# A graph network's edge sort on one NeuronCore: pad records in 25 transfers of four, edge directions made step by step, first positions two buckets ahead

## The chip, the core and the metric

The kernel runs on one NeuronCore of a Trainium2 chip. The core has five engines that work side by side, each through its own queue of instructions in order: TensorE (PE, matrix products; PEld is its loading of weights), VectorE (DVE), ScalarE (ACT), GpSimd (POOL, here above all the issuer of indirect DMAs) and SyncE (SP, which issues plain DMAs). They wait for each other through semaphores. The metric is the device time of one execution in microseconds; lower is better.

## The reference, cut to what matters

The input is a graph of 12,500 nodes with 16 features and 400,000 edges (`src`, `dst`), each edge with a vector of 3 numbers, 48 attributes and 8 more attributes. Two layers of a message network are applied; all sums over edges go to the node `src`:

```python
edge_index = jnp.stack([src, dst])
h = jnp.maximum(_layernorm(x, axis=-1), 0.0)
# layer 0: two passes over the edges, each with its own two-layer edge network
rhat = edge_vec / (jnp.linalg.norm(edge_vec, axis=-1, keepdims=True) + 1e-12)
sh1 = rhat * float(np.sqrt(3.0))
h_edge = jax.nn.relu(edge_attr @ w1 + b1)      # 48 -> 48, per edge
w = h_edge @ w2 + b2                            # 48 -> 320, per edge
msg_s = jnp.einsum('ei,eij->ej', node_attr[dst], wa) * inv
msg_v = jnp.einsum('ei,eij,ec->ejc', node_attr[dst], wb, sh1) * inv
out = _seg_mean(msg, src, N)                    # mean over the edges of a src node
# ... then a second pass with v0, s0 and rhat, and layer 1 with edge_attr_8
```

What the change touches is `rhat`, the unit direction of every edge, and the work that puts the edges in the order of their source node.

## The kernel before

The kernel first sorts the edges into 100 buckets of 125 nodes each (`B` = 100, `LOCAL` = 125), and then runs three passes over the sorted edges. A bucket's edges fill whole units of 128 records; a record is 157 fp32 numbers (628 bytes: the parts of both hidden layers of the edge networks, 8 attributes, the direction, the local node number and `dst`). What is left of a bucket's last unit is filled with pad records. Only the sort is touched by the change. An edge sits at a partition p and a column c of a grid of 128 x 3125 (`C` = 3125). The sort has two blocks, each closed by a barrier of all engines.

**The block `prep`** (L241 to L496). DVE works out the bucket number of each edge. Then comes the count: for each of the 100 buckets DVE makes a 0/1 mask of 128 x 3125 (`eq`, L431 and L441, four buffers) and PE sums it over the partitions with 7 matmuls (L324). DVE may run four masks ahead of PE, by the semaphores `eq_ready` and `eq_used`. Between the masks DVE does thirteen pieces of other work from the list `between`, one piece after every seven or eight masks: eleven pieces make `rhat` for all edges (squares L400, sums L409, the root on ACT at L305, L416, four reciprocals L420, three products L423), two (`table_a`, `table_b`) are the layer norm of `x`. After the count DVE turns counts into starting places: a scan (L448), short steps on 100 numbers, the places of the pads (`pad_to`, L479 to L483), and the bases of each column (L488 to L495). POOL makes constants, waits for `pad_to`, and issues the first 20 of the 100 indirect DMAs that write pads (`write_pads`, L206): each writes 128 pad records, one per partition. A plain DMA from SP (L254) has filled the tail of the array before.

**The block `place`** (L499 to L766). POOL issues the other 80 pad DMAs, waits for all of them (`pads_out`), and then scatters the records: 125 steps of 25 columns, 25 indirect DMAs (L646) in each step, each with 128 records. The record buffer `rec` has two halves, for even and odd steps; ACT may fill a half once its scatter of two steps before has landed (`scattered`, L602). For its record an edge needs its position `pos`. Positions come per chunk of columns (`chunks`: 250, 250, 500 five times, 100, 25): for each bucket DVE compares (L711), PE makes three matmuls (L662 to L665) into one of two PSUM banks, 6 and 7, and DVE copies the result under the mask (L721). The comparison of the next bucket is made before the copy of this one. Chunk 0 (steps 0 to 9) is done ahead of all steps by a loop over 100 buckets (L741); the positions of each later chunk are made during the steps of the chunk before (`ahead`, L569): 10 buckets per step in chunks 0 and 1 (2 per batch), 5 per step after that, and 25 per step in steps 120 to 123.

Each step has 5 batches (k = 0 to 4) of 5 columns: PE transposes attributes (L683), ACT copies them (L618), PE multiplies (L699), ACT takes Relu (L628, `h1_ready`), DVE splits the result into three bf16 parts (L753, L759, L763, `h3_ready`). POOL starts to scatter a step when all five batches are done. At the head of a step ACT copies the small fields, the direction among them (L607), into the record.

Nothing plans the order: every engine's order is that of the code, and the waits between them are those named above.

## Time and profile before

| | us |
|---|---|
| median of three runs | 16753.28 |
| lowest, highest run | 16750.88, 16777.1 |
| time of the profiled execution | 16756.94 |
| span of the core in it | 16755.2 |

| engine | busy in the whole span |
|---|---|
| PE | 13477.0 us, 80% |
| POOL | 12025.6 us, 72% |
| DVE | 9808.7 us, 59% |
| ACT | 8197.6 us, 49% |

The profile has one row for each group of instructions (line, engine, operation, output and input, count, time). Its span runs from the first to the last instruction; the execution's own time is 1.74 us longer. In the profile's time `prep` lasts from 0 to about 302 us, `place` from 302 to 4481 us, and the three passes over the sorted edges, which the change does not touch, fill the rest. Busy shares of the whole span say little about the first 4481 us: there the rows have to be read stage by stage.

### The profile page before, as it was taken

How to read it: one execution, taken by the hardware profiler on the slowest of the kernel's cores; microseconds unless marked ns; L12 is line 12 of the kernel's file. 1: busy time of each engine (PE TensorE's matmuls, PEld its weight loads, DVE VectorE, ACT ScalarE, POOL GpSimd, SP SyncE). 2: the span in 40 equal slices, each digit the busy share in tenths (PEclk: the TensorE clock that was granted, in tenths of full speed). 3: DMA queues.
4: the chain of work that ended last, by engine and by line, in shares of the span. 5: the costliest groups of instructions: out<-in, count | busy, mean ns of one | idle time of the engine just before them, and what ended most of it. 6: DMA issues, size and time to landing. Idle time of an engine off the chain costs nothing. (4 is left out here: it accounts for less than half of the span.)

```text
span 16755.2 us, 297044 instructions
## 1 busy us (share of the span) xinstructions
PE 13477.0 (80%) x76916; PEld 10094.0 (60%) x76916; DVE 9808.7 (59%) x19803; ACT 8197.6 (49%) x24807; POOL 12025.6 (72%) x12553
## 2 busy tenths in 40 slices
PE   5777777765699999999979999999997677777777
PEld 3555555555466666666657666666664666666664
DVE  7554444443466666666656666666664555555554
ACT  0222222222266666666646666666664555555552
POOL 3777777777677777777757777777774777777772
PEclk7555555555567777677666766767766777777776
DMA  1222222222233333333342333333334222222222
GB/s 43 81 84 86 86 86 86 87 86 86 65 59 77 62 73 77 61 75 77 59 66 53 63 60 56 63 58 58 63 56 62 65 75 70 70 75 75 70 70 40
DMA packets 1974307, 1157.76 MB, mean 69 GB/s; under 512 B 1672562, under 2 KB 1845076, under 8 KB 1967288
## 3 DMA queue, kind: packets, MB, share of 16 engines
q1 hardware_dynamic: 1521964, 637.14, 15.8%
q0 software_dynamic: 452144, 518.19, 15.1%
q8 instruction: 98, 1.61, 0.0%
q14 instruction: 101, 0.83, 0.0%
HBM read 761.53 MB, written 392.54 MB: 69 GB/s over the span
## 5 line engine op out<-in xcount | busy, mean ns | idle before, releaser
L1047 POOL DMA_INDIRECT xs_c<-table,at_c x6464 | 6115.3, 946 | 2132.9 <-issue 1874.1
L1124 PE MATMUL ps<-w_part_c,hid_c 97*128 97x320 bf16 x19392 | 4296.3, 393 | 558.4 <-DVE prod_c L1172 549.3
L646 POOL DMA_INDIRECT rec_sorted<-rec,to x3125 | 3031.8, 970 | 1046.1 <-issue 945.2
L1124 PEld LDWEIGHTS ps<-w_part_c,hid_c 97*128 97x128 bf16 x19392 | 2335.0, 125 | 1963.6 <-DVE prod_c L1172 623.0
L1172 DVE TENSOR_TENSOR prod_c<-ps,xs_c 128x640 f32<-128x640 f32 x3232 | 2527.1, 819 | 1613.5 <-DMA xs_c<-table,at_c 1148.7
L1471 POOL DMA_INDIRECT ys<-table,at x2828 | 2737.0, 968 | 865.8 <-issue 814.4
L1136 PEld LDWEIGHTS ps<-msg_c,owns_c 128*128 128x128 f32 x12928 | 2207.7, 252 | 456.2 <-DVE msg_c L1187 221.5
L1180 DVE TENSOR_REDUCE msg_c<-prod_c 128x40 f32<-128x640 f32 (+1 forms) x3232 | 2479.4, 809 | 0.0
L1136 PE MATMUL ps<-msg_c,owns_c 128*128 128x29 f32 (+1 forms) x12928 | 2135.1, 307 | 195.9 <-DVE msg_c L1187 128.7
L699 PE MATMUL ps<-w1s,attr_t 49*128 49x96 f32 x6250 | 1511.7, 425 | 886.9 <-ACT attr_t L618 883.1
L699 PEld LDWEIGHTS ps<-w1s,attr_t 49*128 49x128 f32 x6250 | 1363.1, 323 | 1284.6 <-ACT attr_t L618 1155.0
L1088 ACT ACTIVATE away_c<-iota_p,comp_c 128x128 f32<-128x128 f32 x6464 | 2044.3, 389 | 0.0
L1551 PE MATMUL ps<-h_parts,mask 128*128 128x208 bf16 x9696 | 1368.2, 320 | 614.8 <-DVE mask L1652 614.8
L1082 ACT ACTIVATE hid_c<-ps 96x1024 bf16<-96x1024 bf16 x1616 | 1633.0, 1011 | 191.1 <-PE ps L1112 190.8
L1073 ACT ACTIVATE comp_c<-recs_c 128x52 f32<-128x52 f32 x1616 | 400.0, 248 | 2620.2 <-DVE msg_c L1180 1250.0
L1551 PEld LDWEIGHTS ps<-h_parts,mask 128*128 128x128 bf16 x9696 | 1163.2, 125 | 749.3 <-DVE mask L1652 467.4
L753 DVE SCALAR_TENSOR_TENSOR rest<-ps,rec 128x240 f32<-128x240 f32 x1250 | 451.0, 402 | 1926.3 <-ACT rec L628 1926.3
L1628 DVE TENSOR_TENSOR prod<-ys,comp 128x384 f32<-128x384 f32 (+1 forms) x808 | 506.7, 627 | 1484.0 <-DMA ys<-table,at 1483.6
L1112 PE MATMUL ps<-ident_b,recs_c 128*96 128x128 bf16 x12928 | 1293.5, 258 | 98.2 <-DMA recs_c<-rec_sorted 98.2
L628 ACT ACTIVATE rec<-ps 128x240 bf16<-128x240 f32 x1250 | 395.2, 368 | 1880.9 <-PE ps L699 1880.9
L1567 PE MATMUL ps<-msg,owns 128*128 128x16 f32 x6464 | 916.7, 281 | 422.3 <-ACT sums_sb L1528 422.3
L1567 PEld LDWEIGHTS ps<-msg,owns 128*128 128x128 f32 x6464 | 885.2, 216 | 526.5 <-issue 408.2
(266 smaller groups left out, 14886.4 us busy)
## 6 DMA issues: line engine op xcount, KB each, us to landing
recs_c<-rec_sorted SPq DMA_DIRECT2D x1616, 170.0 KB
xs_c<-table,at_c POOLq DMA_INDIRECT x6464
in<-in_ea SPq DMA_DIRECT2D x125, 600.0 KB
rec_sorted<-rec,to POOLq DMA_INDIRECT x3125
part<-sums SPq DMA_DIRECT2D x48, 1024.0 KB
sums<-sums_c SPq DMA_DIRECT2D x808, 58.0 KB
ys<-table,at POOLq DMA_INDIRECT x2828
part<-sums SPq DMA_DIRECT2D x48, 928.0 KB
```

Of the source, the lines that this page charges most:

```text
L646: nc.gpsimd.indirect_dma_start(out=rec_rows, out_offset=bass.IndirectOffsetOnAxis(ap=to[:, s, k:k + 1], axis=0), in_=rec[:, s, k, :], in_o ...
L699: last = nc.tensor.matmul(ps[:, 4 + half, t * 2 * HID:(t + 1) * 2 * HID], attr_t[:, half, t * P:(t + 1) * P], w1s[:, :, :].rearrange("k l ...
L1047: nc.gpsimd.indirect_dma_start(out=xs[:, slot, t, :], out_offset=None, in_=tab_d, in_offset=bass.IndirectOffsetOnAxis(ap=at[:, slot, t:t + ...
L1082: nc.scalar.activation(hid[0:2 * HID, half].rearrange("k t w e -> k (t w e)"), ps[0:2 * HID, half, :].bitcast(BF16), ACT.Copy).then_inc(hi ...
L1088: last = nc.scalar.activation(away[:, half, t, :], iota_p[:, :], ACT.Square, bias=comp[:, n[1], t, C_NLO:C_NLO + 1])
L1124: last = nc.tensor.matmul(ps[:, 2 + t, 0:320], hid[:, n[1] % 2, t, part // 2, :], w_part[:, part, :], start=(part == 0), stop=(part == 2))
L1136: last = nc.tensor.matmul(ps[:, 6, u * F:(u + 1) * F], owns[:, half, t, :], msg[:, half, t, M - F:], start=(j == 0), stop=(j == UNIT - 1))
L1172: nc.vector.tensor_tensor(prod[:, q], ps[:, 2 + 2 * q:4 + 2 * q, 0:320].rearrange("p t (j i) -> p t j i", i=I), xs[:, slot, 2 * q:2 * q + ...
L1180: last = nc.vector.tensor_reduce(msg[:, half, 2 * q:2 * q + 2, 0:J], prod[:, q], AX.X, ALU.add)
L1471: nc.gpsimd.indirect_dma_start(out=ys[:, slot % Y, t, :], out_offset=None, in_=tab_d, in_offset=bass.IndirectOffsetOnAxis(ap=at[:, slot, t ...
L1551: last = nc.tensor.matmul(ps_rows[:, j, :], mask[:, k, j * P:(j + 1) * P], tab[:, part, k].rearrange("p c f -> p (c f)"), start=(k == 0 an ...
L1567: last = nc.tensor.matmul(ps[:, 6 + slot % 2, u * NS:(u + 1) * NS], owns[:, slot % 4, t, :], msg[:, slot % 4, t, :], start=(j == 0), stop= ...
```

## The change

Four things are done.

1. **Pads.** A pad DMA now writes four records in a row per partition (`PADS` = 4, 2512 bytes), so 25 DMAs write what 100 did. All stand in the block `place`, none in `prep`; the wait for the tail's fill moves with them. The tail that SP fills is 3 x 128 records longer. `pad_to` is 128 x 25; four small copies (32 x 75) pick each quarter's buckets before it is worked out, and three one-column additions ahead of the count shift `order`.
2. **Directions.** The eleven pieces on `rhat` leave the count; `between` holds nothing, `table_a`, `table_b`. In each of the 125 steps DVE now makes squares and their sums at the head of the step (`length`), ACT takes the root of 25 columns in batch k = 1, and DVE adds, inverts and multiplies in batch k = 3 (`direction`), straight into the record. ACT's copy of the direction goes.
3. **First positions.** In the loop over the 100 buckets of chunk 0 the comparison runs two buckets ahead, with four mask buffers and four PSUM banks (6, 7, 4, 5) in place of two. The positions made during the steps stay one ahead.
4. The loop of PE over those buckets takes four per round in place of two.

```diff
+    PADS = 4
+    LAST = G * GU * UNIT * P - E - B * UNIT * P + P + (PADS - 1) * P
...
+            def write_pads(d):
                 nc.gpsimd.indirect_dma_start(
+                    out=rec_d.rearrange("g u (q j) f -> (g u q) (j f)", j=PADS),
+                    out_offset=bass.IndirectOffsetOnAxis(ap=pad_to[:, d:d + 1], axis=0),
...
-                    pool.wait_ge(fill_out, 16)
-                    pool.wait_ge(pads_placed, 1)
-                    for b in range(pads_early):
-                        write_pads(b)
...
-                    nc.scalar.activation(f1[:, :], f0[:, :], ACT.Sqrt).then_inc(rt_ready, 1)
...
+                    for k in range(1, PADS):
+                        of = order[k * P // PADS:(k + 1) * P // PADS, :]
+                        nc.vector.tensor_scalar(of, of, float(-k * P // PADS), None, ALU.add)
...
-                    between = [directions_a, lambda: directions_b(1), lambda: directions_b(2), directions_c,
-                               lambda: directions_d(0), lambda: directions_d(1), lambda: directions_d(2),
-                               lambda: directions_d(3), lambda: directions_e(0), lambda: directions_e(1),
-                               lambda: directions_e(2), table_a, table_b]
+                    between = [lambda: None, table_a, table_b]
...
+                    for k in range(PADS):
+                        rows_of = slice(k * P // PADS, (k + 1) * P // PADS)
+                        last = nc.vector.tensor_copy(ends_of[rows_of, :, :], ends_bc[rows_of, :, :]
+                                                     .rearrange("p e (d k) -> p e d k", k=PADS)[:, :, :, k])
...
-                        nc.scalar.activation(small[:, :, C_RHAT:C_RHAT + 3], rhat[:, cols, :], ACT.Copy)
...
+                            if k == 1:
+                                act.wait_ge(norm_asked, st + 1)
+                                nc.scalar.activation(root[:, :], norm[:, :], ACT.Sqrt).then_inc(norm_ready, 1)
...
-                    for b in range(pads_early, B):
-                        write_pads(b)
-                    pool.wait_ge(pads_out, 16 * B)
+                    pool.wait_ge(fill_out, 16)
+                    for d in range(B // PADS):
+                        write_pads(d)
+                    pool.wait_ge(pads_out, 16 * (B // PADS))
...
                     compare(0, 0, 0)
-                    with dve.Fori(0, B // 2) as i:
-                        for s in range(2):
-                            position(0, 2 * i + s, s)
+                    compare(0, 1, 1)
+                    w = chunks[0]
+                    with dve.Fori(0, B // 4) as i:
+                        for s in range(4):
+                            b = 4 * i + s
+                            dve.wait_ge(copied, b)
+                            compare(0, b + 2, (s + 2) % 4)
+                            dve.wait_ge(table_ready, b + 1)
+                            dve.sem_inc(dve_turn, 1)
+                            nc.vector.copy_predicated(pos[:, 0:w], eq[:, s, 0:w].bitcast(U16),
+                                                      ps[:, BANKS[s], 0:w]).then_inc(copied, 1)
+                    dve.wait_ge(v_in, 16)
+
+                    def length(st):
+
+                        v = rhat[:, bass.ds(st * STEP, STEP), :]
+                        nc.vector.tensor_tensor(squares[:, :, :], v, v, ALU.mult).then_inc(dir_link, 1)
+                        dve.wait_ge(dir_link, 4 * st + 1)
+                        nc.vector.tensor_reduce(norm[:, :], squares[:, :, :], AX.X, ALU.add).then_inc(norm_asked, 1)
+
+                    def direction(st, s):
+
+                        dve.wait_ge(norm_ready, st + 1)
+                        nc.vector.tensor_scalar(norm[:, :], root[:, :], 1e-12, None, ALU.add).then_inc(dir_link, 1)
+                        dve.wait_ge(dir_link, 4 * st + 2)
+                        nc.vector.reciprocal(norm[:, :], norm[:, :]).then_inc(dir_link, 1)
+                        dve.wait_ge(dir_link, 4 * st + 3)
+                        nc.vector.tensor_tensor(rec[:, s, :, SMALL + C_RHAT:SMALL + C_RHAT + 3], rhat[:, bass.ds(st * STEP, STEP), :],
+                                                norm[:, :].unsqueeze(2).to_broadcast([P, STEP, 3]), ALU.mult)\
+                          .then_inc(dir_link, 1)
...
+                        length(st)
...
                             dve.wait_ge(h1_ready, m + 1)
+                            if k == 3:
+                                direction(st, s)
```

How the instructions move is shown at three places. First DVE in the count, in the block `prep`; `eq<-bucket,iota_p` is the mask of a bucket, L400 and L409 before make the squared length of the edge vectors (line numbers of the changed kernel differ). Before:

```order
L431 TENSOR_SCALAR eq<-bucket,iota_p 128x3125 x4
L400 TENSOR_TENSOR f<-rhat 128x3125
L438 UNCONDITIONAL_BRANCH
L441 TENSOR_SCALAR eq<-bucket,iota_p 128x3125 x4
L438 REGISTER_ALU
L438 COMPARE_AND_BRANCH
L400 TENSOR_TENSOR f<-rhat 128x3125
L409 TENSOR_TENSOR f<-f 128x3125
```

Now, from the first four masks to the end of the first loop (this loop makes 32 masks in 8 rounds) and to the layer norm behind it:

```order
L399 TENSOR_SCALAR eq<-bucket,iota_p 128x3125 x4
L406 UNCONDITIONAL_BRANCH
...
L409 TENSOR_SCALAR eq<-bucket,iota_p 128x3125
L406 REGISTER_ALU
L406 COMPARE_AND_BRANCH
L174 TENSOR_REDUCE lnv<-x_sb 100x125
L175 TENSOR_SCALAR lnv<-lnv 100x125
L176 TENSOR_TENSOR h_sb<-x_sb,lnv 100x2000
```

Between the masks stood a long fp32 pass after every seven or eight of them; now 36 masks stand ahead of the first other work.

Second, POOL from the last constant of `prep` to the first scatters. L213 is the barrier between the blocks. Before:

```order
L293 AFFINE_SELECT spread<-ones_b 100x12800
L207 DMA rec_sorted<-pad,pad_to 413696x157 x20
L213 UNCONDITIONAL_BRANCH
L632 UNCONDITIONAL_BRANCH
L207 DMA rec_sorted<-pad,pad_to 413696x157 x80
L646 DMA rec_sorted<-rec,to 413696x157 x50
```

Now:

```order
L294 AFFINE_SELECT spread<-ones_b 100x12800
L213 UNCONDITIONAL_BRANCH
L612 UNCONDITIONAL_BRANCH
L207 DMA rec_sorted<-pad,pad_to 103424x628 x25
L627 DMA rec_sorted<-rec,to 413696x157 x50
```

The 20 pad DMAs ahead of the barrier and the 80 behind it have become 25 behind it.

Third, DVE in batch k = 3 of a step of chunk 0; `rest`, `rec` are the split into parts. Before:

```order
L711 TENSOR_SCALAR eq<-bucket,iota_p 128x250
L721 COPY_PREDICATED pos<-eq,ps 128x250
L753 SCALAR_TENSOR_TENSOR rest<-ps,rec 128x240 x2
L759 CAST rec<-rest 128x5x48 x2
L763 TENSOR_TENSOR rec<-rest,rec 128x5x48 x2
```

Now, and with the head of a step behind the batch k = 4 of the step before:

```order
L702 COPY_PREDICATED pos<-eq,ps 128x250
L745 TENSOR_SCALAR norm<-root 128x25
L747 RECIPROCAL norm<-norm 128x25
L749 TENSOR_TENSOR rec<-rhat,norm 128x25x3
L765 SCALAR_TENSOR_TENSOR rest<-ps,rec 128x240 x2
L771 CAST rec<-rest 128x5x48 x2
...
L775 TENSOR_TENSOR rec<-rest,rec 128x5x48 x2
L738 TENSOR_TENSOR squares<-rhat 128x75
L740 TENSOR_REDUCE norm<-squares 128x25
L692 TENSOR_SCALAR eq<-bucket,iota_p 128x250
```

Two short instructions stand ahead of the first comparison of a step, three ahead of the split of batch 3. On ACT the order has one table load, ahead of the first Sqrt, before and now.

## Rows read from the trace of the kernel before

**Rows 1.** Busy time by stretch: PE, PEld, DVE, ACT, POOL; clock, DMA share, GB/s.

```profile
770.00:1107.00 337.00, 274.37 (x1035) 165.68 (x1034) 202.51 (x492) 70.86 (x193) 243.56 (x250) 0.58 0.26 81
1107.00:4254.00 3147.00, 2284.94 (x8922) 1621.86 (x8922) 1462.76 (x3973) 721.82 (x1980) 2392.80 (x2476) 0.53 0.27 86
4254.00:4481.00 227.00, 117.79 (x650) 93.69 (x650) 99.75 (x343) 36.42 (x100) 150.13 (x150) 0.50 0.20 63
```

**Rows 2.** The reciprocals' group, 47 to 235 us: busy, mean ns, idle before.

```profile
L420 DVE RECIPROCAL f<-f 128x781 f32<-128x781 f32 (+1 forms) x4 | 20.1, 5030 | 0.0
```

**Rows 3.** Timeline, PE in the count: start, duration, idle before it.

```profile
49.05 7.13 PE L324 MATMUL ps<-eq,pick 128*100 128x448 bf16 x28 [22.39 <-DVE eq L431]
...
165.49 10.89 PE L324 MATMUL ps<-eq,pick 128*100 128x448 bf16 x56 [1.55 <-DVE eq L441]
...
208.02 13.19 PE L324 MATMUL ps<-eq,pick 128*100 128x448 bf16 x56 [6.83 <-DVE eq L441]
223.16 10.89 PE L324 MATMUL ps<-eq,pick 128*100 128x448 bf16 x56 [1.96 <-DVE eq L441]
```

**Rows 4.** Timeline, DVE and POOL around the barrier.

```profile
267.18 3.86 POOL L207 DMA_INDIRECT rec_sorted<-pad,pad_to  x1 [0.30 <-issue]
...
275.51 3.42 DVE L495 SCALAR_TENSOR_TENSOR base_lo<-f 100x3125 f16<-100x3125 f32 x1
...
297.77 0.96 POOL L207 DMA_INDIRECT rec_sorted<-pad,pad_to  x1 [0.30 <-issue]
301.56 1.12 DVE L707 MEMSET attr_t<- 49x1280 f32 x1 [22.63 <-PEq L213]
```

**Rows 5.** Timeline, the first positions and the first step.

```profile
377.44 0.29 DVE L711 TENSOR_SCALAR eq<-bucket,iota_p 128x250 bf16<-128x250 bf16 x1
377.64 0.44 DVE L721 COPY_PREDICATED pos<-eq,ps 128x250 f32<-128x250 uint16 x1
378.23 0.29 DVE L711 TENSOR_SCALAR eq<-bucket,iota_p 128x250 bf16<-128x250 bf16 x1
378.81 0.43 DVE L721 COPY_PREDICATED pos<-eq,ps 128x250 f32<-128x250 uint16 x1 [0.29 <-PE ps L665]
...
401.71 0.39 ACT L606 ACTIVATE rec<-in 128x200 f32<-128x200 f32 x1 [194.86 <-DVE pos L721]
```

**Rows 6.** POOL: pads by group in 302 to 402 us, and the first scatter.

```profile
L207 POOL DMA_INDIRECT rec_sorted<-pad,pad_to x79 | 76.7, 970 | 26.9 <-issue 23.8 <-POOLq L213 3.2
...
433.62 0.96 POOL L646 DMA_INDIRECT rec_sorted<-rec,to  x1 [30.03 <-DVE rec L763]
```

**Rows 7.** Timeline, DVE and PE in a batch of chunk 1.

```profile
897.20 0.34 DVE L711 TENSOR_SCALAR eq<-bucket,iota_p 128x500 bf16<-128x500 bf16 x1
897.69 0.58 PE L662 MATMUL ps<-eq,tri_b 128*128 128x500 bf16 x1 [1.98 <-DVE eq L711]
```

**Rows 8.** Short operations, timeline: DVE and ACT.

```profile
0.83 1.28 ACT L305 ACT_TABLE_LOAD   x1 [0.83 <-PEq L1818]
216.96 0.93 DVE L182 RECIPROCAL lnv<-lnv 100x125 f32<-100x125 f32 x1
257.87 0.26 DVE L481 TENSOR_TENSOR pad_f<-pad_f,spare 128x100 f32<-128x100 f32 x1
258.16 0.26 DVE L482 TENSOR_TENSOR pad_f<-pad_f,ends_bc 128x100 f32<-128x100 f32 x1
```

**Rows 9.** Step ends: timeline; waits in 1200 to 4200 us; timeline again.

```profile
499.16 0.39 ACT L606 ACTIVATE rec<-in 128x200 f32<-128x200 f32 x1 [1.94 <-DMA rec_sorted<-rec,to]
500.30 0.99 POOL L646 DMA_INDIRECT rec_sorted<-rec,to  x1 [2.63 <-DVE rec L763]
...
POOL rec_sorted L646 <- DVE rec L763: 1.2, 4, 0.3
...
2022.21 0.73 DVE L763 TENSOR_TENSOR rec<-rest,rec 128x240 bf16<-128x240 f32 x2
2029.59 0.38 ACT L606 ACTIVATE rec<-in 128x200 f32<-128x200 f32 x1 [8.92 <-DMA rec_sorted<-rec,to]
```

84 lines of the change are left out of this document (34 added, 50 removed).

## The prediction

> **What bounds the kernel now.** I read the table of stretches first, cut at the places where the sort changes its manner of work [rows 1]. The passes from 4481 us on get the same records in the same order, so only what moves the end of the sort moves the end of the kernel. In the long stretch from 1107 to 4254 us POOL is busy 2392.80 us of 3147, and its idle time is the 0.30 us of issue behind each DMA: 100 steps take about 31.5 us each, which is 25 DMAs by 1.26. POOL sets the pace there. The waits of that stretch say the same: POOL waited for DVE four times, 1.2 us in all [rows 9]. Before it lie three parts in which POOL isn't the bound: the count in `prep`, the first positions, and the steps of chunks 0 and 1, where a step takes 33.7 us (337.00 by ten; POOL is busy 243.56 of it) [rows 1]. In the last stretch, 4254 to 4481 us, POOL is busy 150.13 of 227, in four steps that make 25 buckets' positions each.
>
> So the time of the kernel is the time of the first scatter (433.62 us [rows 6]), plus what the steps of chunks 0, 1 and 7 take above POOL's pace, plus constants. An earlier first scatter comes through to the end in full; an extra microsecond on DVE in a step counts only where DVE is in the loop that sets the step.
>
> **The count.** With nothing between masks DVE needs under 1 us for a mask and PE more: eight masks of 7 matmuls took 10.89 us, 1.34 apart once the overlap of the last is taken off [rows 3]. PE becomes the bound of the count. The new sum: the first matmul at 49.05 plus 0.45 (three one-column additions at 0.15, an estimate from the short steps [rows 8]); 100 masks by 1.34 = 134.0; the first four masks slow as now, 7.13 against 4 by 1.34, so 1.8; the layer norm's first part stands after 36 masks as it stands now after a run, and costs PE its idle 6.83 and a slow restart (13.19 against 10.89, 2.3), 9.1 in all; its second part 1.96 [rows 3]. Sum 196.4, against the end of the last matmuls at 223.16 + 10.89 = 234.05: **37.6 us earlier**. The pieces that go held DVE much longer (the four reciprocals alone 20.1 [rows 2]), but a part of that lay under PE's work, so I go by PE. Bounds: 30, if each of the two bodies of loop costs PE another gap as small pieces do now (1.55 [rows 3]), and 39, if the second part of the layer norm hides.
>
> **Pads and the barrier.** Now DVE ends its last pass of `prep` at 275.51 + 3.42 = 278.93, and the barrier waits for POOL's twentieth pad, 297.77 + 0.96 = 298.73; DVE goes on 2.83 us later, at 301.56 [rows 4]. Without pads in `prep` DVE's end is the last: **19.8 us earlier**. The four copies add 0.8 and the five short steps on 25 columns in place of 100 save 0.5 (estimates from 0.29 us from one step's start to the next [rows 8]): 0.3 later.
>
> Behind the barrier POOL has 25 pad DMAs. A row of four times the length is not in the trace. By the count of rows a DMA costs the same, 0.97 + 0.30 us [rows 6], and the last is issued 32 us behind the barrier; if the cost went by bytes, 3.9 + 0.3 us and 104. The first scatter stands 433.62 - 301.56 = 132 us behind the barrier, and with what the next parts save and add still 115. Both ends lie inside it, so I take nothing for the pads: their cover is the first positions and the first step. From 4.5 us a piece on they would be late.
>
> The trace shows what stretches such a DMA: beside the long fp32 passes of DVE one took 3.86 us, later ones 0.96 [rows 4]. The Trainium skill ("SBUF — State Buffer", section "SBUF: two separate sides") says that VectorE in a two-port mode holds GpSimd off their shared ports, so that descriptors cannot be written until it is done. By that rule the new pads gain too, since short operations stand beside them; it changes nothing in the sum, but it is a warning for the short fp32 operations put into each step, and is priced as a rival below.
>
> **First positions.** A bucket takes (401.71 - 301.56) / 100 = 1.0 us with its start-up. DVE alone could go faster: comparison to copy 0.20, copy to next comparison 0.59 (377.44, 377.64, 378.23), but then the copy at 378.81 waits 0.29 for PE [rows 5]. With the comparison a bucket earlier PE has 0.79 us more for the same work, and the wait should go. 100 by (0.98 - 0.80) = **18 us**. Bounds: 5, if PE's three matmuls and the semaphores take the wait's place, and 19.
>
> **The directions in the steps.** Five short DVE operations. None of their shapes is in the trace; the nearest are 100 columns at 0.26, 0.29 from start to start, and a reciprocal of 125 columns at 0.93 [rows 8], which for 25 columns gives 0.3 (what each column adds is about 0.0064 by the 5030 ns for 781 [rows 2]). I take `length` as 0.5 (0.25 each) and `direction` as 0.8 (0.2 + 0.3 + 0.3). On ACT a copy goes and a Sqrt comes behind `h1_ready`, where ACT waits for PE anyway: 0.1 earlier at the head, nothing more.
>
> - From step 20 to 119 the whole is hidden. DVE ends a step at 2022.94; ACT may fill the next when the scatter before has landed, at 2029.59. A landing comes 1.5 us behind POOL's end of a step (500.30 - 2.63 = 497.67, ACT at 499.16), so POOL took up that step at about 2028.1: 5 us of slack against 1.3 [rows 9].
> - Chunk 1 (ten steps): here PE waits 1.98 us for the second comparison, and starts 0.49 after it [rows 7]. DVE's split, its comparison, PE's matmuls and ACT's Relu form one loop, and what is put into DVE's part comes out in the step. Full price 1.3 by ten = 13; some of it lies in ACT's wait for the scatter. I take 10 (5 to 13).
> - Chunk 0 (ten steps): the same loop, but every other step begins with a wait for the buffer, behind which `length` hides. I take 3 (0 to 13).
> - Steps 120 to 123: four by 1.1, so 4.4. First step: its directions, 1.1.
> - POOL's own pace: a DMA averages 2392.80 / 2476 = 0.966 us against 0.96 at least [rows 1, 4], 0.15 us a step for the 40 DVE operations now in it. Five more would be 0.02 a step, 2 us in all.
>
> The Trainium skill ("ScalarE: Activation LUTs", section "Table sets: the hidden batching unit") advises batching ScalarE's functions by table set; a Sqrt between Relu and Copy in every step goes against it if they lay in different sets. The trace has one table load of 1.28 us [rows 8], and Sqrt, Copy and Relu all follow it. The same page says that cheap functions are in every set, so I price no load; two a step would cost 2.6 us, hidden from step 20 on and some 60 us elsewhere.
>
> **The sum.** -37.6 + 0.3 - 19.8 - 18 + 1.1 + 3 + 10 + 4.4 + 2 = **-54.6 us**. The profiled execution took 16756.94 us (span 16755.2), 3.7 above the median of the runs; it becomes 16702.3, and the median 16753.3 becomes 16698.7. I give 16699.
>
> **Rivals.**
>
> 1. *The steps cost double.* Each new operation waits for the one before through a semaphore and some read a register first; if `length` and `direction` together take 2.6 us or more, chunks 0, 1 and 7 take 36 in place of 18.5: gain 37, time 16716; at 3 us each and both chunks in full, 24 steps give 72 and the gain is all but gone. For it: PE's waits in the loop [rows 7]. Against it: short steps follow each other in 0.29 us with such waits [rows 8]. 13 in 100.
> 2. *The first positions gain little.* PE's chain of matmuls becomes the bound at once, or the count gets gaps: 5 in place of 18, 30 in place of 37.6. Gain 34, time 16719. For it: DVE's wait for PE is 0.29 at every other bucket only, so something near PE's rate is already reached. Against it: DVE and PE run one after the other there. 12 in 100.
> 3. *The short operations hold POOL off* (slower than before). If each new one kept POOL from writing descriptors for its own duration, a step would grow by 1.3 us, 100 steps by 130 and the kernel to 16753 - 55 + 130 = 16828. It decides from 0.55 us a step on. For it: 3.86 us beside long passes [rows 4]. Against it: the 40 operations of a step, fp32 ones too, cost POOL 0.15 us together [rows 1]. 4 in 100.
> 4. *Four-record pads are dear:* beyond 4.5 us a piece the first scatter waits for them; at 6 us it comes 37 us later, time 16736. Against it: nothing in the rows goes by bytes. 3 in 100.
>
> Forecast 66 in 100, the rest something unnamed. A measurement of this kernel can tell about 0.2%, 33.5 us, from no change: faster means below 16719.8. The forecast and most of rival 1 are faster, rival 2 falls about on the bound, rival 4 and the dear end of rival 1 are the same, rival 3 is slower: 0.79, 0.17, 0.04. Range: the best bounds together (39, 20, 19, steps 8) give a gain of 70, 16683; rivals 1 and 2 together give 17, 16736, and I stop at 25, 16728, which leaves under 2 in 10 outside.
>
> **What would show it.** In the changed profile: the last count matmul near 197 us, with PE idle once for about 7 us; no POOL DMA between the constants and the barrier; DVE's first instruction of `place` near 244 us; 25 pads at 1.0 to 1.3 us each; the loop of first positions 80 us long without waits for PE; the first scatter near 360 us; steps of chunk 1 at 34.7 us; from chunk 2 on 31.7 and POOL's mean at 0.97. It would be wrong if a step from 20 on grew at all, if PE's clock fell during the denser count (10.89 us for 56 matmuls of 448 columns is the 2.4 GHz level, but the rows show no busy stretch longer than eight masks [rows 3]), or if the wait for PE stayed in the first positions.

## The result, and the profile after

| | before | after |
|---|---|---|
| median, us | 16773.42 (11 runs) | 16730.2 (11 runs) |
| lowest and highest run | 16750.88, 16779.93 | 16706.68, 16734.85 |
| time of the profiled execution | 16756.94 | 16706.68 |
| span | 16755.2 | 16705.0 |

The ratio is 0.9974, 95% interval 0.9965 to 0.9983: 43 us faster by the medians, 50.2 by the two profiled spans. The forecast was a gain of 54.6 and a time of 16699 (16683 to 16728). The gain is within its bounds, the time is not: 16730.2 lies above the range. The gain is 0.26%, small but clear of the interval.

The changed kernel by stages (columns as in [rows 1]; the cuts are the first scatter, the starts of steps 10, 20 and 119, and the last scatter):

```profile
357.97:698.42 340.45, 248.57 (x1050) 173.49 (x1050) 189.58 (x552) 72.72 (x200) 241.80 (x251) 0.52 0.26 81
698.42:1039.78 341.36, 270.98 (x1035) 162.19 (x1035) 213.56 (x542) 70.59 (x194) 243.84 (x251) 0.59 0.26 80
1039.78:4197.74 3157.96, 2285.54 (x8922) 1624.85 (x8922) 1557.14 (x4468) 717.46 (x1980) 2403.88 (x2475) 0.52 0.27 86
4197.74:4432.25 234.51, 117.86 (x650) 93.89 (x650) 104.78 (x366) 36.62 (x100) 149.87 (x149) 0.50 0.19 61
```

The kernel before, cut at the same steps (433.62, 770.28, 1107.55, 4254.22, 4480.51), has 336.7, 337.3, 3146.7 and 226.3 us [rows 1].

The lead at the first scatter is 433.62 - 357.97 = 75.65 us. Chunk 0 gives back 3.8, chunk 1 4.1, steps 20 to 119 11.3, steps 119 to the end 8.2. 48.3 reach the end of the sort, and the passes, which nothing touches, were 2 us shorter. "Steps 20 to 119" here and below runs from the start of step 20 to the start of step 119: 99 steps, 2475 scatter DMAs. In it POOL is busy some 11 us longer with the same DMAs (2403.88 against 2392.80 [rows 1], where one DMA more lies across the cut).

The count, in the changed kernel's timeline of PE (start, us, then the group; the bracket is the idle time before it and what ended it):

```profile
50.14 49.75 PE L318 MATMUL ps<-eq,pick 128*100 128x448 bf16 x252 [24.30 <-DVE eq L399]
106.72 45.09 PE L318 MATMUL ps<-eq,pick 128*100 128x448 bf16 x224 [6.83 <-DVE eq L409]
154.18 44.62 PE L318 MATMUL ps<-eq,pick 128*100 128x448 bf16 x224 [2.37 <-DVE eq L409]
198.64 1.48 PE L322 MATMUL ps<-zb 128*100 128x448 bf16 x7
```

The 24.30 us are the wait for the first mask (22.39 before [rows 3]). In the count PE is idle 6.83 and 2.37 us, and three stretches of 45 to 50 us stay at the 2.4 GHz level (139.46 us for 700 matmuls, 1.39 for the seven of a mask; the granted clock from 50 to 198 us is 0.95). They end at 198.80, against 234.05 before [rows 3]: 35.2 us earlier.

DVE around the barrier and in the first positions, and then POOL, both of the changed kernel:

```profile
240.90 3.42 DVE L468 SCALAR_TENSOR_TENSOR base_lo<-f 100x3125 f16<-100x3125 f32 x1
245.14 1.12 DVE L688 MEMSET attr_t<- 49x1280 f32 x1 [0.82 <-PEq L213]
248.02 0.29 DVE L692 TENSOR_SCALAR eq<-bucket,iota_p 128x250 bf16<-128x250 bf16 x1 [0.15 <-DVE pos L731]
248.22 0.43 DVE L731 COPY_PREDICATED pos<-eq,ps 128x250 f32<-128x250 uint16 x1
248.80 0.29 DVE L692 TENSOR_SCALAR eq<-bucket,iota_p 128x250 bf16<-128x250 bf16 x1
249.00 0.43 DVE L731 COPY_PREDICATED pos<-eq,ps 128x250 f32<-128x250 uint16 x1
...
245.62 1.79 POOL L207 DMA_INDIRECT rec_sorted<-pad,pad_to  x1 [229.39 <-POOLq L213]
247.71 0.97 POOL L207 DMA_INDIRECT rec_sorted<-pad,pad_to  x1 [0.31 <-issue]
248.99 0.96 POOL L207 DMA_INDIRECT rec_sorted<-pad,pad_to  x1 [0.30 <-issue]
357.97 0.96 POOL L627 DMA_INDIRECT rec_sorted<-rec,to  x1 [80.19 <-DVE rec L775]
```

DVE opens the second block at 245.14, 0.82 us behind its last pass, in place of 301.56 [rows 4]. From copy to copy of the first positions it is 0.78 us (248.22 to 249.00), and behind the first, which waits 0.70 us, no copy waits for PE, as the one at 378.81 did before [rows 5]; ACT's first copy of a step comes at 325.74 in place of 401.71. A pad DMA of four records costs POOL 0.96 + 0.30 us (the first one 1.79), as one of a single record did [rows 6], and the last is issued at 276.81, 81 us before the first scatter.

### The profile page after: what moved, and what is told of

Read it like the earlier page. It is cut to its first block and busy times, and to the rows that moved or that the text cites. A ratio compares the mean times of both kernels' runs of the same rounds, so it can differ in the third digit from the quotient of the medians.

```text
span 16705.0 us, 298104 instructions
## 1 busy us (share of the span) xinstructions
PE 13471.8 (81%) x76916; PEld 10097.5 (60%) x76916; DVE 9883.8 (59%) x20423; ACT 8193.5 (49%) x24806; POOL 11943.0 (71%) x12478
```

## Experiments

All stage times below are of one profiled execution each, with the same cuts. Four kernels ran beside each other on a chip in each of three sets. "Long" counts scatter DMAs of 1.02 us and more in steps 20 to 119; PEclk is the share of TensorE's full clock that was granted. dirs_back, dirs_twice, pads_of_one, one_ahead, length_only, direction_only and length_late were executed once each, so their times as a whole are not compared.

| kernel | first scatter | chunk 0 | chunk 1 (PEclk) | steps 20-119 | 119 to end | rest of span | long |
|---|---|---|---|---|---|---|---|
| before | 433.6 | 336.7 | 337.3 (0.58) | 3146.7 | 226.3 | 12274.7 | 113 |
| after | 358.0 | 340.4 | 341.4 (0.59) | 3158.0 | 234.5 | 12272.8 | 201 |
| dirs_back | 393.4 | 335.4 | 338.0 (0.58) | 3145.0 | 226.8 | 12322.3 | 93 |
| dirs_twice | 359.9 | 346.5 | 368.1 (0.54) | 3160.7 | 239.2 | 12315.0 | 264 |
| pads_of_one | 374.6 | 338.9 | 338.8 (0.60) | 3159.2 | 234.2 | 12325.7 | 221 |
| one_ahead | 379.4 | 340.6 | 352.3 (0.55) | 3158.7 | 233.5 | 12323.1 | 222 |
| table_pieces | 345.3 | 340.8 | 352.5 (0.54) | 3160.3 | 231.3 | 12291.8 | 228 |
| part_in_count | 345.2 | 335.6 | 341.8 (0.56) | 3159.4 | 227.0 | 12293.4 | 218 |
| length_only | 357.4 | 333.8 | 337.9 (0.58) | 3146.8 | 230.9 | 12291.0 | 111 |
| direction_only | 357.8 | 340.1 | 338.9 (0.59) | 3160.8 | 230.6 | 12286.8 | 220 |
| length_late | 359.1 | 338.6 | 340.6 (0.58) | 3156.7 | 232.4 | 12292.4 | 202 |
| moved | 359.8 | 339.5 | 348.6 (0.54) | 3162.1 | 232.9 | 12291.1 | 195 |
| part_moved | 345.2 | 336.3 | 338.7 (0.58) | 3161.8 | 227.0 | 12296.7 | 198 |
| after_again | 358.3 | 341.0 | 350.2 (0.55) | 3158.1 | 235.1 | 12286.1 | 200 |

**dirs_back.** The eleven pieces on `rhat` go back into the count, the two parts per step go. On ACT the copy of the direction comes back and the root per step goes.

```diff
-                    between = [lambda: None, table_a, table_b]
+                    between = [directions_a, ..., lambda: directions_e(2), table_a, table_b]
...
-                        length(st)
...
-                            if k == 3:
-                                direction(st, s)
```

> The directions go back into the count (eleven long DVE pieces there, none in the steps); pads of four and the comparison two ahead stay. Theory A (the five short DVE operations lengthen POOL's DMAs while it sets the pace): the 99 steps from the 20th to the 119th take 3147 us, as before the change, not 3158 as after it. Rival B (that difference of 11 us is drift between executions, or comes from the pads): 3158 again. Both: the steps of chunks 0 and 1 give back 8 us, steps 119 to 123 give back 8 us, and the count ends at 235 us, 36 later than in the changed kernel. Sum by A: 36 - 27 = 9 us slower than the changed kernel in the profile; by B 20.

The first scatter comes at 393.4, 35.5 us later; chunks 0 and 1 take 673.4 (8.4 less), steps 20 to 119 3145.0, the end 226.8 (7.7 less). So the 11.3 us of the long stretch belong to the directions in the steps, together with what they change on ACT. The last scatter comes at 4438.6 us, only 6.3 us later than in the changed kernel: of the 35.5 us that the count won by this part of the change, 29.2 came back in the steps.

**dirs_twice.** Each of the five DVE operations is made twice in a step, in a chain.

```diff
-                        dve.wait_ge(dir_link, 4 * st + 1)
+                        dve.wait_ge(dir_link, 9 * st + 1)
+                        nc.vector.tensor_reduce(norm[:, :], squares[:, :, :], AX.X, ALU.add).then_inc(dir_link, 1)
+                        dve.wait_ge(dir_link, 9 * st + 2)
+                        nc.vector.tensor_tensor(squares[:, :, :], v, v, ALU.mult).then_inc(dir_link, 1)
...
```

> Each of the five short DVE operations is done twice in each step (nine link signals in place of four). Theory A: the price of the steps doubles in every stage: steps 20 to 119 take 3158 + 11 = 3169 us, chunks 0 and 1 another 8 us, steps 119 to 123 another 8, the whole 27 us more than the changed kernel. Rival B (the 11 us of steps 20 to 119 are drift): 3147 to 3158 there, the whole 16 more. Rival C (a limit of slack: the chain of a step grows by 1.3 us to about 2.6 of 5): nothing further in steps 20 to 119 beyond A.

Steps 20 to 119 grow by 2.7 us, not by another 11. So there is no fixed price per operation: something else than the amount of work decides. Chunk 1 grows by 26.7, far above its 8: TensorE's granted clock is 0.54 in it, and 0.59 in the kernel it is compared with.

**pads_of_one.** Pads of single records, all 100 DMAs behind the barrier.

```diff
-    PADS = 4
+    PADS = 1
```

> The changed kernel with one record per pad row again: 100 pad DMAs, all behind the barrier. If the cover is as I worked it out (first scatter 112 us behind the barrier): POOL issues the last pad 126 us behind it, so the first scatter waits for pads and comes near 374 us, 16 us later than in the changed kernel, and the end as much. Rival (pads would also be hidden as hundred, the barrier alone made the gain): first scatter at 358. The barrier still opens at 245 us by both.

```profile
371.12 0.96 POOL L207 DMA_INDIRECT rec_sorted<-pad,pad_to  x1 [0.30 <-issue]
374.60 0.95 POOL L627 DMA_INDIRECT rec_sorted<-rec,to  x1 [2.52 <-DMA rec_sorted<-pad,pad_to]
```

In this kernel's timeline of POOL the first scatter waits for the last pad's landing, at 374.60, 16.6 us later than with pads of four. In the changed kernel that wait is not there: the pads are hidden, and the four-record DMAs are what hides them.

**one_ahead.** The first positions look one bucket ahead again, with two banks; the loops of DVE and PE are back at two buckets per round with it.

```diff
-                    with dve.Fori(0, B // 4) as i:
-                        for s in range(4):
...
+                    with dve.Fori(0, B // 2) as i:
+                        for s in range(2):
+                            position(0, 2 * i + s, s)
```

> The changed kernel with the comparison one bucket ahead in the first positions, two mask buffers and two banks. If the wait for PE is what that part of the change took away: the first positions take 98 us in place of 79, the first scatter comes near 376 us, the end 18 later. Rival (the clock or the four-per-round loop made it quicker): under 8 us later.

The first scatter comes at 379.4, 21.4 us later (18 were forecast). DVE's wait for PE is back in the timeline of DVE of this kernel:

```profile
300.55 0.44 DVE L702 COPY_PREDICATED pos<-eq,ps 128x250 f32<-128x250 uint16 x1
301.14 0.29 DVE L692 TENSOR_SCALAR eq<-bucket,iota_p 128x250 bf16<-128x250 bf16 x1
301.71 0.44 DVE L702 COPY_PREDICATED pos<-eq,ps 128x250 f32<-128x250 uint16 x1 [0.28 <-PE ps L646]
```

**table_pieces.** The layer norm's two blocks become seven.

```diff
-                    between = [lambda: None, table_a, table_b]
+                    between = [lambda: None, t_1, t_2, t_3, t_4, t_5, t_6, t_7]
```

> The changed kernel with one edit: the layer norm that stands in the count as two long blocks is cut into seven pieces, one after each of the first seven bodies of masks. In the changed kernel PE idles 24.30 us before the first long stretch of masks and 6.83 and 2.37 us before the next two. Theory A (PE idles because one block of DVE work is longer than the masks that PE still has): with pieces of a few us PE idles less, the first scatter comes 9 to 11 us before the 358 us of the changed kernel, at 347 to 349, and the time is 0.06% below it, a ratio to the kernel before of 0.9968. Theory B (the work on DVE is the same, and DVE is the bound of the first third of the count): the count ends within 2 us of now, first scatter 356 to 360, ratio 0.9974. Everything behind the first scatter stays: chunks 0 and 1 682 us, steps 20 to 119 3158 us, steps 119 to 123 234 us.

```profile
50.14 135.37 PE L318 MATMUL ps<-eq,pick 128*100 128x448 bf16 x700 [22.31 <-DVE eq L416]
185.35 1.48 PE L322 MATMUL ps<-zb 128*100 128x448 bf16 x7
```

PE makes all 700 matmuls of the count in one stretch; what it had waited between masks is gone, and the first scatter comes 12.7 us earlier. (The 24.30 us that the expectation names lie ahead of the first mask; here they are 22.31.) Time 16705.99 us, ratio 0.9965 (0.9952 to 0.9979), with chunk 1 in its longer form.

**part_in_count.** As table_pieces, and the directions of the first 500 columns and of the last 125 are made in short pieces in the count; only chunks 2 to 6 make them per step.

```diff
+    EARLY, LATE = chunks[0] + chunks[1], sum(chunks[:7])
...
+                    between = [lambda: None] + pieces
...
-                        length(st)
+                        if in_steps(n):
+                            length(st)
```

> The layer norm in pieces as in the other kernel of this set, and the edge directions of the first 500 columns (chunks 0 and 1) and of the last 125 (steps 120 to 124) made once, within the count, in short pieces; only chunks 2 to 6 make them per step. Theory A (an operation in a step costs where DVE is in the loop that sets the step, and 625 columns in the count cost a fifth of the 36 us that 3125 cost there): chunks 0 and 1 take 673 us as with all directions in the count (682 in the changed kernel), steps 119 to 123 take 227 us (234.5), the count ends 5 to 8 us later than with the layer norm in pieces alone, the first scatter at 352 to 356 us; net some 10 us better than that kernel and 20 better than the changed kernel, ratio to the kernel before 0.9962. Steps 20 to 119 about 3155 (twenty of the hundred have no short operations any more or fewer). Theory B (what is taken out of the steps comes back in the count): first scatter at 362 or later, ratio 0.9974 or above.

```profile
50.15 136.36 PE L326 MATMUL ps<-eq,pick 128*100 128x448 bf16 x700 [24.35 <-DVE eq L460]
```

In the timeline of PE the count is one stretch again. The added pieces cost the count 1.0 us (136.36 against 135.37): DVE has room between the masks as long as no piece is long. The first scatter stands at 345.2, better than the 352 to 356 expected; chunk 0 and the end take within 1.1 us what they took before the change. Time 16695.93 us, ratio 0.9959 (0.9945 to 0.9972).

**length_only.** The three operations in batch k = 3 are left out, and ACT's copy of the (raw) vector is back.

```diff
+                        nc.scalar.activation(small[:, :, C_RHAT:C_RHAT + 3], rhat[:, cols, :], ACT.Copy)
...
-                            if k == 3:
-                                direction(st, s)
```

> The changed kernel without its second part per step: the squares and their sum stay at the head of a step and ACT's Sqrt stays, the three operations behind them (add, reciprocal, product) are left out, and ACT copies the raw vector into the record, so the directions are not normalised. Steps 20 to 119 took 3146.7 us before and 3158.0 after, by longer DMA instructions of POOL. Theory A (the two operations at the head of a step push the comparisons and the rest of DVE's work against POOL's DMAs): nearly all of the 11.3 us stays, 3156 to 3159 us, 180 or more DMAs of 1.02 us and more. Theory B (each added operation takes its share, two of five): 3151 us, some 150 such DMAs. Theory C (the part behind k = 3 does it): 3147 us, about 113.

**direction_only.** The squares, their sum and the root are left out; the root is a constant.

```diff
-                                act.wait_ge(norm_asked, st + 1)
-                                nc.scalar.activation(root[:, :], norm[:, :], ACT.Sqrt).then_inc(norm_ready, 1)
...
-                        length(st)
```

> The changed kernel without its first part per step: the squares, their sum and ACT's Sqrt are left out, the root is a constant 1, and only the add, the reciprocal and the product stay before the fourth split of a step, so the directions are not normalised. Theory A (the operations at the head do it): steps 20 to 119 take 3146 to 3149 us, about 113 DMAs of 1.02 us and more. Theory B (each of the five takes its share, three of five): 3153.5 us, some 165. Theory C (the part behind k = 3 does it): 3158 us, about 200.

The groups of POOL's scatters in steps 20 to 119 (count, then busy time and mean ns, then idle time and what ended it), of the kernel before:

```profile
L646 POOL DMA_INDIRECT rec_sorted<-rec,to x2476 | 2393.5, 967 | 754.4 <-issue 752.6 <-DVE rec L763 1.8
```

of the changed kernel:

```profile
L627 POOL DMA_INDIRECT rec_sorted<-rec,to x2475 | 2403.9, 971 | 754.1 <-issue 743.1 <-DVE rec L775 11.0
```

of length_only:

```profile
L628 POOL DMA_INDIRECT rec_sorted<-rec,to x2475 | 2392.6, 967 | 754.1 <-issue 752.6 <-DVE rec L774 1.5
```

and of direction_only:

```profile
L624 POOL DMA_INDIRECT rec_sorted<-rec,to x2475 | 2406.7, 972 | 754.1 <-issue 744.4 <-DVE rec L772 9.7
```

The idle time is the same 754 us in all; a wait for DVE, where one is named, is as long as the issue gap that it replaces. The difference is in the DMAs' own time. The two operations at the head cost nothing (3146.8 us, 111 long), and the kernel with the three others and without ACT's copy has all of it (3160.8, 220 long). My theory A, the head of the step, falls, and so does B. C fits, but the two kernels differ in ACT's copy too, which comes back to this below.

What do the three do? For each of the 25 DMAs of a step I summed what it took above 0.96 us, over steps 20 to 118 (POOL's instructions, by their place in the step):

| place in the step | 7th | 11th | 15th | 18th | 19th | 21st | 22nd | all |
|---|---|---|---|---|---|---|---|---|
| before | 4.7 | 5.4 | 2.0 | 4.4 | 0.1 | 0.0 | 0.0 | 17.9 |
| length_only | 4.3 | 4.9 | 1.9 | 5.1 | 0.1 | 0.0 | 0.1 | 17.8 |
| direction_only | 11.9 | 2.4 | 0.5 | 0.0 | 6.8 | 9.2 | 0.2 | 31.8 |
| after | 11.7 | 2.3 | 0.5 | 0.0 | 3.8 | 8.4 | 0.1 | 27.8 |
| moved | 11.7 | 2.5 | 0.7 | 10.8 | 0.3 | 0.0 | 4.4 | 33.0 |

Only a few places of a step carry nearly all of it (in the changed kernel the 7th DMA is long in 77 of the 99 steps, the 21st in 57, the 19th in 53): it is a matter of when DVE's work meets them.

**length_late.**

```diff
-                        length(st)
                         for k in range(per):
...
+                            if k == 0:
+                                length(st)
```

> The changed kernel with one edit: the squares and their sum stand behind the first position of a step, in place of ahead of it; the other three stay ahead of the fourth split. All the runs so far show one pattern: a DMA instruction of POOL is longer than 0.96 us only when a comparison starts from 0.1 to 0.3 us (then by the offset less 0.05) or from 0.37 to 0.6 us (by the offset less 0.37) behind its start, and which DMAs of a step these are hangs on where DVE's work stands in the step. Theory A (phase alone decides): the fifth comparison comes 0.6 us earlier, at 26.0 us in the step, some 0.5 us behind the start of the 21st DMA, as with the second part alone; steps 20 to 119 take 3160 us (3158.0 in the changed kernel, 3146.7 before), the 7th, 19th and 21st DMA of a step are the long ones. Theory B (the added operations themselves hold POOL off, wherever they stand): 3158 us, with the long ones where they were.

3156.7 us, with the 7th, 19th and 21st long (11.3, 4.3 and 8.0). That tells little: A had said 3160 and B 3158.

**moved.** As length_late, and:

```diff
-                            if k == 3:
+                            if k == 4:
                                 direction(st, s)
```

> The changed kernel with the same operations at other places: the squares and their sum behind the first position of a step, the add, reciprocal and product ahead of the fifth split in place of the fourth. Theory A (phase alone decides): the fourth comparison is back at 22.3 us in a step, 0.65 us behind the start of the 18th DMA, and the fifth at 26.1, 0.7 behind the 21st, both behind the stretch of a DMA in which a comparison lengthens it; only the 7th stays long. Steps 20 to 119 take 3144 to 3150 us (3158.0 in the changed kernel), the sum of DMA time above 0.96 us falls from 28 to 15 to 20 us, and the kernel is 8 to 14 us faster than the changed one: ratio to the kernel before 0.9968 where the changed kernel has 0.9974. Theory B (the five operations hold POOL off, wherever they stand): 3158 us, ratio 0.9974.

3162.1 us, ratio 0.9981 (0.9972 to 0.999): neither of the two. The long places did move, from the 19th and 21st to the 18th and 22nd, which B does not allow, but none was saved. The timelines of DVE and POOL of this kernel show why:

```profile
2027.86 0.73 DVE L776 TENSOR_TENSOR rec<-rest,rec 128x240 bf16<-128x240 f32 x2
2028.51 0.35 DVE L692 TENSOR_SCALAR eq<-bucket,iota_p 128x500 bf16<-128x500 bf16 x1
...
2027.94 1.17 POOL L627 DMA_INDIRECT rec_sorted<-rec,to  x1 [0.30 <-issue]
```

The comparison starts 0.57 us behind the DMA and not 0.65 as I had worked out. Eight hundredths were enough to make it long.

**part_moved.** The edit of moved on top of part_in_count.

> The kernel with the layer norm in pieces and the directions of chunks 0, 1 and 7 made in the count (ratio 0.9959), with the per-step operations of chunks 2 to 6 at the new places of the kernel moved. Theory A (phase alone decides): steps 20 to 119 take 3145 to 3150 us (3159.4 there), all else stays, 10 to 14 us faster: ratio 0.9952. Theory B: 3159 us, ratio 0.9959.

3161.8 us, and 16700.42 us, ratio 0.9957 (0.9944 to 0.9971): the same as part_in_count within the interval. Again the move gained nothing.

**after_again.** The changed kernel, no edit.

> The changed kernel unaltered, beside the three others on one chip. The sort should take what it took (first scatter 358, chunks 0 and 1 682, of which chunk 1 up to 10 more where PE's granted clock in it is below 0.59, steps 20 to 119 3158, last scatter at 4432 us), and the rest of the span shows the level of this execution: 12273 us in the first profile, 12287 to 12326 in the others. If the levels of before and after differ by chance only, the ratio comes out at 0.9974 again, between 0.9965 and 0.9983.

The ratio is 0.9974 again (0.9963 to 0.9984), with medians 16725.6 and, of 18 runs, 16771.29. The sort repeats to a microsecond but for chunk 1, 350.2 in place of 341.4.

**What makes a DMA long.** The expectations above name the comparison, and give it two windows behind a DMA's start. Rows of the changed kernel's timeline speak against it. In chunk 1:

```profile
849.23 0.96 POOL L627 DMA_INDIRECT rec_sorted<-rec,to  x1 [0.30 <-issue]
849.45 0.35 DVE L692 TENSOR_SCALAR eq<-bucket,iota_p 128x500 bf16<-128x500 bf16 x1
```

This comparison stands 0.22 us behind the DMA's start, in the middle of the first window, but has no third pass of the split ahead of it, and the DMA takes 0.96. In chunk 1 nine such comparisons stand in the first window and eight in the second, all beside DMAs of 0.96 or 0.97. And here no comparison stands where the window wants it, but the third pass (L775) does, and the DMA is long:

```profile
2055.32 0.73 DVE L775 TENSOR_TENSOR rec<-rest,rec 128x240 bf16<-128x240 f32 x2
2055.45 1.11 POOL L627 DMA_INDIRECT rec_sorted<-rec,to  x1 [0.30 <-issue]
2055.97 0.23 DVE L738 TENSOR_TENSOR squares<-rhat 128x75 f32 x1
2056.46 0.35 DVE L692 TENSOR_SCALAR eq<-bucket,iota_p 128x500 bf16<-128x500 bf16 x1
...
2037.05 0.73 DVE L775 TENSOR_TENSOR rec<-rest,rec 128x240 bf16<-128x240 f32 x2
2037.44 1.18 POOL L627 DMA_INDIRECT rec_sorted<-rec,to  x1 [0.30 <-issue]
2037.70 0.34 DVE L692 TENSOR_SCALAR eq<-bucket,iota_p 128x500 bf16<-128x500 bf16 x1
```

Almost everywhere the comparison starts 0.65 us behind the third pass, so it had only marked the place. The next table takes each scatter DMA from 2000 to 2600 us, in seven profiles (before, after, dirs_twice, length_only, direction_only, length_late, moved), and says what DVE was doing 0.10 us behind its start (the moment that divides the kinds most cleanly; the commonest kinds are listed):

| DVE at that moment | DMAs | long, 1.02 us or more |
|---|---|---|
| nothing | 1660 | 1 |
| third pass of the split (two inputs in SBUF), first / second of the pair | 88 / 210 | 62 / 150 |
| comparison (bf16, one input) | 70 | 19 |
| product `rhat` by `norm`, second of a pair (two inputs in SBUF) | 12 | 11 |
| product, single or first of a pair | 14 | 0 |
| second pass of the split (cast, one input) | 458 | 0 |
| first pass of the split (input in PSUM) | 324 | 3 |
| copy under the mask (input in PSUM) | 304 | 2 |
| add or reciprocal of `norm` | 82 | 0 |

A pair is split in halves here, and a record's edge may be off by some hundredths, so the kinds with a few long ones are at the border of their neighbours, and the 14 products had only just begun. So the comparison is not innocent either; it acts when it runs at that moment, and not in the two windows that I had given it.

At the full resolution of the records the relation is closer still. All 2690 long DMAs of steps 20 to 119 in the fourteen profiles (2486 beside a third pass, 132 beside a comparison, 72 beside a product or the squares) have an operation of one of these three kinds running 0.10 us behind their start, and each takes the time from its own start to that operation's end, plus 0.83 us (mean 0.832, standard deviation 0.003). In the row at 2055.45 the first of the two third passes ends 0.28 us behind the DMA's start, and the DMA takes 1.11; in the row at 2027.94 it ends 0.33 behind, and the DMA takes 1.17. So POOL's instruction comes to a point 0.13 us behind its start (0.96 less 0.83) at which it waits until DVE's operation ends. It waits only for an operation that had started first: of the 24 comparisons in chunk 1 that run at that moment, the 19 that started 0.09 us or more ahead of the DMA stand beside DMAs of 0.98 to 1.08 us, the other five beside 0.96 to 1.00. And of the 245 third passes in the fourteen long stretches that start less than 0.05 us ahead of a DMA, 80 take at most 0.41 us beside a long DMA, and 165 take 0.44 to 0.48 us beside one of 0.96 or 0.97: one of the two waits for the other, never both.

The Trainium skill ("SBUF — State Buffer", section "SBUF: two separate sides") says that of VectorE and GpSimd whichever starts first holds the shared ports for its whole instruction, VectorE in a two-port mode or with two inputs in SBUF, the latter only against a GpSimd operation that reads SBUF. The trace agrees with the order of starts and with the kinds: operations on two SBUF inputs and comparisons of bf16 stand in the long rows, the cast (0 of 458), the reciprocal and what reads PSUM do not.

What moved those passes? In a step of the changed kernel the first three comparisons stand 0.16 us earlier than before (7.80, 12.60 and 17.42 us behind the start of POOL's step by the median of steps 20 to 119, against 7.96, 12.76 and 17.58), and so do the third passes 0.65 ahead of them. The fourth stands 0.7 later, behind `direction` (23.1 against 22.4). The fifth third pass started 0.11 us behind the start of the 21st DMA and now starts 0.13 ahead of it. The 0.16 fit ACT's head of a step, which has lost a copy. ACT's head in the kernel before, and then in the changed one:

```profile
2029.59 0.38 ACT L606 ACTIVATE rec<-in 128x200 f32<-128x200 f32 x1 [8.92 <-DMA rec_sorted<-rec,to]
2029.88 0.25 ACT L607 ACTIVATE rec<-rhat 128x75 f32 x1
...
2030.36 1.27 ACT L618 ACTIVATE attr_t<-ps 48x640 f32<-48x640 f32 x2
```

```profile
1040.97 0.39 ACT L584 ACTIVATE rec<-in 128x200 f32<-128x200 f32 x1 [11.12 <-DMA rec_sorted<-rec,to]
...
1041.58 1.27 ACT L595 ACTIVATE attr_t<-ps 48x640 f32<-48x640 f32 x2
```

From the head's start to the first copy of attributes, which PE needs to go on, it is 0.77 us with the copy of the direction and 0.61 without. In the three kernels whose long stretch has that copy (before, dirs_back, length_only) the first comparison stands at 7.95 or 7.96; in the eleven others it stands between 7.77 and 7.84, whatever they do with `length` and `direction`. The cost follows: with the copy (before, length_only) the 7th and 21st DMA together cost 4.7 and 4.3 us, without it (direction_only, after) 21.1 and 20.1; the 18th and 19th changed places by `direction` and cost less in sum after (3.8) than before (4.5). So the larger part of the 11 us seems to come from the copy that was taken away from ACT, not from what was added on DVE. That the copy sets the first three places is shown by the fourteen kernels; that the cost comes from it and not from `direction` is argued from the places, since no kernel has `direction` and the copy together.

## Why the prediction was wrong, and where it was right

By its own steps, from the two first profiles:

| term | forecast | measured |
|---|---|---|
| count | -37.6 | 234.05 to 198.80: -35.2 |
| end of `prep` on DVE | +0.3 | +0.6 |
| pads out of `prep`, barrier | -19.8 | -21.8 |
| first positions | -18 | 100.15 to 80.60: -19.6 |
| first step | +1.1 | +0.3 |
| chunk 0 | +3 | +3.8 |
| chunk 1 | +10 | +4.1 |
| steps 20 to 119, POOL's pace | +2 | +11.3 |
| steps 119 to the end | +4.4 | +8.2 |
| passes | 0 | -1.9 |
| sum | -54.6 | -50.2 |

- **The starting level failed.** The time was worked out from the median of the three runs shown, 16753.3. Eleven runs of the same kernel have 16773.4, and the later sets 16763.9 and 16771.3. That alone puts the answer 20 us too low, and 11 us come from the size of the gain. With the median of eleven runs in the same sum it would have been 16719, and the measured time would have lain inside a range as wide. The range took its width from the terms of the change alone and gave nothing to the level. The runs shown spanned 26 us, which could have warned. Where the level differs it is in the rest of the span: 12273 and 12275 us in the first two profiles, 12286 to 12326 in the twelve others, of kernels that all do the same there.
- **"POOL's own pace", 2 us, was mis-sized: 11.3.** It was priced as five operations more of an average kind, 0.02 us a step. ACT's copy that went was counted as 0.1 us at the head of a step and nothing more. The overlap as such held: POOL's idle time stayed at 754 us, and the cost lies in the DMAs' own time. The prediction had named the sign itself, that it would be wrong if a step from 20 on grew at all: it grew from 31.79 to 31.90 us (the 31.5 of the prediction took the 99 steps for 100). The average hid that 113 of 2475 DMAs carry most of the excess, at three or four places of a step, and that what matters is where DVE's third passes fall. Rival 3 (the operations themselves hold POOL off, 1.3 us a step) is refuted too: doubling them added 2.7 us in a hundred steps.
- **Chunk 1 over-priced, the end under-priced.** `length` took 0.50 us and `direction` 0.80, as forecast (0.5 and 0.8):

```profile
870.51 0.23 DVE L738 TENSOR_TENSOR squares<-rhat 128x75 f32 x1
870.78 0.23 DVE L740 TENSOR_REDUCE norm<-squares 128x25 f32<-128x75 f32 x1
894.58 0.18 DVE L745 TENSOR_SCALAR norm<-root 128x25 f32<-128x25 f32 x1 [2.32 <-ACT rec L605]
894.79 0.32 DVE L747 RECIPROCAL norm<-norm 128x25 f32<-128x25 f32 x1
895.14 0.24 DVE L749 TENSOR_TENSOR rec<-rhat,norm 128x75 f32<-128x75 f32 x1
```

  So the price of the operations was right, and what a step makes of it was not. In chunk 1 it is 0.4 us a step in place of 1.0 at the clock of this profile, and 1.3 in the one of after_again. In the last four steps it is 2.0 in place of 1.1: each part alone costs there 1.1 a step (length_only +4.6, direction_only +4.3 over four). Why more than its own length, stays open. Rival 1 is out all the same: the first step, chunks 0 and 1 and the end cost 16.4 us together, where 18.5 were forecast and 36 by the rival.
- **The count.** PE is the bound as forecast. It began at 50.14 us in place of 49.5, its matmuls took 139.46 us in place of 138.1 (100 masks by 1.34 and the slow starts), and its two gaps 6.83 and 2.37 in place of 6.83 and 1.96: 2.4 us in all. TensorE's granted clock did not fall in the denser count: 0.95, against 0.93 in the count before.
- **Barrier, pads, first positions** stand as forecast: no pads in `prep`, 24 of the 25 at 0.96 or 0.97 us, no wait for PE in the loop behind the first. The Trainium skill ("ScalarE: Activation LUTs", section "Table sets: the hidden batching unit") says that relu and copy stand in every table set, and the trace agrees: with Sqrt, Copy and Relu in every step, ACT has no table load in the sort behind the one at 0.82 us. Rivals 2 and 4 are out, and pads_of_one shows what the four-record pads are worth, 16.6 us.
- Between the 50.2 us of the two profiles and the 43.2 of the medians lie 7 us. Both profiled executions were at the low end of their runs. Chunk 1 has two forms, 337 to 342 us at a granted clock of 0.56 to 0.60, and 349 to 353 at 0.54 or 0.55 (four of the fourteen profiles: one_ahead, table_pieces, moved, after_again; dirs_twice, at 368 and 0.54, is beyond it). All four make directions in chunk 1, but five others that do (after, pads_of_one, direction_only, length_late and, in part, length_only) don't show it. Whether the change makes the longer form more frequent is not settled by one profile each.

## What to carry to other kernels

Where an engine works in a steady rhythm at the bound, an operation added or taken away on another engine is not priced by its length or by an average: look at which of the rhythm's instructions are longer than the least, what ran beside them at their start, and whether the change moves just that. Ask it of what is taken away too. What is put between the pieces of a loop whose partner is the bound costs nothing if each piece is short and something if one is long: seven pieces in place of two gave 12.7 us, and nine more took 1.0. And a forecast of an absolute time has to give its range the spread of the runs as well as the terms of the change.

The best version here is part_in_count (16695.93 us, 0.9959) or part_moved (16700.42, 0.9957); their intervals overlap, and table_pieces' too.

## What the runs showed of the hardware that was not expected

- An indirect DMA of 128 rows costs POOL 0.96 us whether a row has 628 or 2512 bytes.
- Such an instruction grows to as much as 1.20 us when an operation of DVE on two SBUF inputs, or a comparison of bf16, has started ahead of it and still runs 0.13 us behind its start: it then ends 0.83 us behind that operation's end. It does not grow beside a cast or a reciprocal.
- The same ten steps of one kernel took 341.4 and 350.2 us in two executions, with 0.59 and 0.55 of TensorE's clock granted.
